# Set 1's first layer with tokens on partitions, and h put in order through VectorE's blocks and rows of out

**Trace summary.** How to read it: one execution, slowest core, us unless ns; L and a number is a source line. 1 busy time by engine, 2 the same in 40 slices (tenths; PEclk the granted TensorE clock), 3 DMA queues, 4 the chain that set the end, 5 groups by cost and what they waited for, 6 DMA issues and landing times.

```text
span 115.1 us, 1984 instructions
## 1 busy us (share of the span) xinstructions
PE 110.7 (96%) x591; PEld 97.9 (85%) x591; DVE 63.1 (55%) x148; ACT 49.8 (43%) x106; POOL 23.2 (20%) x76
## 2 busy tenths in 40 slices
PE   6899999999999999999999999999999999999990
PEld 6799888888888889999999888888888889999980
DVE  3677964686497757459594444342242243425531
ACT  4094575745767572435443172422342242333220
POOL 5686000520000041241632007000000000020240
PEclk9999999999999999999999999999999999999999
DMA  2899994994232542002234234100000000001102
GB/s 90 255 340 320 296 213 76 238 285 136 57 66 61 128 101 79 18 0 76 60 92 131 57 95 129 49 0 0 0 6 0 0 0 0 0 0 46 48 6 91
DMA packets 17932, 10.48 MB, mean 91 GB/s; under 512 B 9986, under 2 KB 17282, under 8 KB 17922
## 3 DMA queue, kind: packets, MB, share of 16 engines
q1 hardware_dynamic: 17634, 10.10, 33.0%
q10 hardware_dynamic: 288, 0.26, 0.7%
HBM read 8.26 MB, written 2.10 MB: 90 GB/s over the span
## 4 chain that ended last, share of the span: by engine, by line
PE 54%; issue 34%; POOL 5%; DVE 2%; POOLq 2%; ACT 1%; DVEq 0%
PE y_ps L681 4%; PE y_ps L680 4%; PE y_ps L679 4%; PE gate_ps L625 4%; PE gate_ps L627 4%; PE gate_ps L631 4%; PE up_ps L625 4%; PE up_ps L631 4%; PE up_ps L627 4%; POOL out_sb L392 3%; PE gate_ps L566 2%; PE up_ps L641 1%; PE up_ps L640 1%; PE gate_ps L641 1%; PE gate_ps L640 1%
## 5 line engine op out<-in xcount | busy, mean ns | idle before, releaser
L856 DVE TENSOR_TENSOR sg<-up_ps,sg 128x512 f32<-128x512 f32 x16 | 11.1, 692 | 25.9 <-PE up_ps L642 22.0
L470 ACT ACTIVATE hT_hi<-sg 128x512 fp32r<-128x512 f32 x16 | 10.1, 630 | 22.8 <-DVE sg L856 22.8
L679 PE MATMUL y_ps<-wdx,hT_hi 128*128 128x320 f32 (+1 forms) x64 | 19.8, 309 | 0.0
L680 PE MATMUL y_ps<-wdx,hT_hi 128*128 128x320 f32 (+1 forms) x64 | 19.7, 307 | 0.0
L681 PE MATMUL y_ps<-wdx,hT_lo 128*128 128x320 f32 (+1 forms) x64 | 19.7, 308 | 0.0
L382 POOL COPY ad_grp<-ad_raw 128x128 f32 x32 | 9.5, 338 | 45.3 <-DVE wdx L842 34.8
L464 ACT ACTIVATE sg<-gate_ps 128x512 f32<-128x512 f32 x16 | 9.6, 599 | 10.1 <-PE gate_ps L642 7.8
L860 DVE TENSOR_TENSOR hT_lo<-sg,hT_hi 128x512 fp32r<-128x512 f32 x16 | 10.9, 682 | 4.9 <-ACT hT_hi L470 4.9
L392 POOL TENSOR_TENSOR out_sb<-out_sb,x_tok 128x256 f32<-128x256 f32 x7 | 5.2, 738 | 41.0 <-ACT out_sb L482 41.0
L680 PEld LDWEIGHTS y_ps<-wdx,hT_hi 128*128 128x128 f32 x64 | 12.1, 188 | 0.1
L679 PEld LDWEIGHTS y_ps<-wdx,hT_hi 128*128 128x128 f32 x64 | 12.0, 188 | 0.1
(11 more groups left out here) (134 smaller groups left out, 205.0 us busy)
## 6 DMA issues: line engine op xcount, KB each, us to landing
w_raw<-in_Wg SPq DMA_DIRECT2D x4, 256.0 KB, 4.4
w_raw<-in_Wu SPq DMA_DIRECT2D x4, 256.0 KB, 4.8
b_raw<-in_B_all SPq DMA_DIRECT2D x8, 128.0 KB, 4.3
w_raw<-in_Wd SPq DMA_DIRECT2D x2, 512.0 KB, 5.6
bd_raw<-in_B_all SPq DMA_DIRECT2D x32, 32.0 KB, 1.7
out_dram<-x_blk SPq DMA_DIRECT2D x32, 32.0 KB, 1.6
x_tok<-out_dram SPq DMA_DIRECT2D x8, 128.0 KB, 2.2
out_dram<-out_sb SPq DMA_DIRECT2D x8, 128.0 KB, 1.7
```

Of the source, the lines that this page charges most:

```text
L470: act.activation(hT_hi[:, j % KK], sg[:, j % 2], ACT.Copy).then_inc(hT_hi_ready, 1)
L679: pe.matmul(ps, hT_hi[:, t, group(g)], hi, start=(start and t == ts[0]), stop=False, skip_group_check=True)
L680: pe.matmul(ps, hT_hi[:, t, group(g)], lo, start=False, stop=False, skip_group_check=True)
L856: dve.tensor_tensor(sg[:, j % 2], up_ps[j % 2][:], sg[:, j % 2], ALU.mult).then_inc(h_ready, 1)
```

**Starting point.**

| what | value |
|---|---|
| time, median of 3 | 117.36 us (116.6 to 117.49) |
| the profiled execution | 116.94 us, span 115.1 us |
| PE busy | 110.7 us (96%), 591 matmuls |
| PEld busy | 97.9 us (85%) |
| DVE busy | 63.1 us (55%) |
| ACT busy | 49.8 us (43%) |
| POOL busy | 23.2 us (20%) |
| granted TensorE clock | 0.998 |
| DMA packets, bytes | 17932, 10.48 MB |

**Reference program.**

```python
# x [32, 32, 256]; idx [32], one adapter (0..7) for each sample
x = x + einsum('bct,bcd->bdt', x, w0[idx])            # conditional layer: 32 x 32 mix of tokens
lin(v, W, A, B) = v @ W + (v @ A[idx]) @ B[idx]       # rank 16, own adapter of each sample
h = silu(lin(x, Wg, Ag, Bg)) * lin(x, Wu, Au, Bu)     # 256 -> 1024
out = x + lin(h, Wd, Ad, Bd)                          # 1024 -> 256
```

**Change tried.** Set 0's first layer stays. In set 1 each group of 128 tokens is taken by itself, tokens on partitions and 512 hidden units as columns, in two parts i per group (8 parts, `PARTS`). The rank part uses the own rows of B of the group's 4 samples (4 x 2 x 16 = 128 rows: every rank twice, once against B's high part and once against its rest), gathered from DRAM for each group; the second layer of groups 1 to 4 comes between the groups (`AHEAD`). h then has tokens on partitions. For seven of the eight parts it is brought to hidden units on partitions by VectorE's 32 by 32 blocks, a write to rows of `out` and a read back; the last is transposed on TensorE.

```diff
+    AHEAD = {GU: 1, GU + 1: 2, GU + 2: 3, GU + 3: 4}
+            def gather_b(g):                         # on SyncE's queue
+                    sp.wait_ge(b_grp_ready, 2 * (g - GU))
+                for s in range(SG):
+                    rows = B_all[bass.ds(ns[s], 1), :, 0:2 * I].rearrange("a r i -> (a r) i")
+                    sp.dma_start(b_rows[s * C:(s + 1) * C], rows).then_inc(b_grp_in, 16)
+            def write_h(i):
+                sp.wait_ge(h_blk_ready, i + 1)
+                if i >= 2:
+                    sp.wait_ge(h_in[i - 2 if i < PARTS - 2 else i - 1], 16 * SG)
+                for a in range(SG):
+                    sp.dma_start(h_rows(i)[:, :, a * C:(a + 1) * C],
+                                 h_blk(i)[a * C:(a + 1) * C].rearrange("p (b j) -> p b j", j=C)).then_inc(h_out[i], 16)
+            def read_h(i):
+                sp.wait_ge(h_out[i], 16 * SG)
+                if i >= 2:
+                    sp.wait_ge(hT_lo_ready, KK + i - 1)
+                for b in range(SG):
+                    sp.dma_start(h_back[b * C:(b + 1) * C, i % 2],
+                                 h_rows(i).rearrange("i (t b) n -> b i t n", b=SG)[b]).then_inc(h_in[i], 16)
...
             for g in range(GU, G):                   # SyncE, set 1
+                i = Q * (g - GU)
+                if g + 2 < G:
+                    gather_b(g + 2)
+                write_h(i)
+                store(AHEAD[g])
+                if g == GU:
+                    gather_bd(G - 1)
+                read_h(i)
+                if i + 1 < PARTS - 1:
+                    write_h(i + 1)
+                    read_h(i + 1)
...
-            def rank_in_of_set1():                   # 12 matmuls of 512 columns
+            def rank_in_own(g):
+                for k in range(K):
+                    pe.matmul(ps, xs_hi[:, k, group(g)], a_hi[:, :, k], start=(k == 0), stop=False)
+                    pe.matmul(ps, xs_hi[:, k, group(g)], a_lo[:, :, k], start=False, stop=False)
+                    mm = pe.matmul(ps, xs_lo[:, k, group(g)], a_hi[:, :, k], start=False, stop=(k == K - 1))
+            def main_own(i, m):
+                if i >= 2:
+                    pe.wait_ge((silu_ready, h_ready)[m], KK + i - 1)
+                else:
+                    pe.wait_ge(x1_blk_ready, G)
+                for k in range(K):
+                    pe.matmul(ps, xs_hi[:, k, group(g)], w_hi[:, m, ts, k], start=(k == 0), stop=False)
+                    pe.matmul(ps, xs_hi[:, k, group(g)], w_lo[:, m, ts, k], start=False, stop=False)
+                    pe.matmul(ps, xs_lo[:, k, group(g)], w_hi[:, m, ts, k], start=False, stop=False)
+            def ranks_own(i, m):
+                rows = b_grp[g % 2][:, m, q * I // Q:(q + 1) * I // Q].rearrange("p (c n t) -> p c t n", t=T, n=P)
+                pe.matmul(ps, xt_hi[:, m, group(g)], rows, start=False, stop=False)
+                pe.matmul(ps, xt_lo[:, m, group(g)], rows, start=False, stop=True
+                          ).then_inc((gate_done, up_done)[m], 1)
+            def turn_last():
+                for t in range(QT):
+                    mm = pe.transpose(hT_last_ps[:, t], sg[:, (PARTS - 1) % 2, t * P:(t + 1) * P], ident[:])
...
+            for g in range(GU, G):                   # TensorE, set 1
+                i = Q * (g - GU)
+                if g > GU:
+                    rank_in_own(g)
+                second_layer(AHEAD[g])
                 if g == GU:
-                    main(KK, 0)
-                    main(KK, 1)
-                    rank_out(g - 1)
-                    ranks_of_first(KK)
-                    for j in range(KK + 1, J):
-                        tile(j)
-                    down(g, range(KK)).then_inc(down_done, 1)
+                    rank_in_own(g)
+                main_own(i, 0)
+                main_own(i, 1)
+                rank_out(AHEAD[g])
+                ranks_own(i, 0)
+                ranks_own(i, 1)
+                for m in range(2):
+                    main_own(i + 1, m)
+                    ranks_own(i + 1, m)
+            second_layer(G - 3)
+            turn_last()
+            second_layer(G - 2)
...
+            def b_rest_group(g):                     # VectorE; ScalarE rounds the same 2 x 1024 columns
+                for m in range(2):
+                    dve.scalar_tensor_tensor(out=b_grp[g % 2][:, m], in0=b_rows[:, m * I:(m + 1) * I], scalar=is_lo[:],
+                                             in1=b_grp[g % 2][:, m].bitcast(F32), op0=ALU.mult, op1=ALU.add
+                                             ).then_inc(b_grp_ready, 1)
+            def h_turn(i):
+                dve.wait_ge(h_ready, KK + i + 1)
+                if i >= 2:
+                    dve.wait_ge(h_out[i - 2], 16 * SG)
+                dve.transpose(h_blk(i), sg[:, i % 2]).then_inc(h_blk_ready, 1)
...
+            b_rest_group(GU)                         # VectorE, set 1
+            rank_place(0)
+            rank_lo(0)
+            for g in range(GU, G):
+                x1_lo(g)
+            ad_rest(2)
+            bd_rest(2)
+            for g in range(GU, G):
+                x1_turn(g)
+            first_own = adapters(ENG.DVE, GU)
+            for g in range(GU, G):
+                d, i = AHEAD[g], Q * (g - GU)
+                rank_place(d)
+                if g == GU:
+                    rx_place(g, first_own)
+                rank_lo(d)
+                if g == GU:
+                    rx_rest(g)
                 if g + 1 < G:
-                    ad_rest(g + 1)
+                    b_rest_group(g + 1)
+                hidden(KK + i)
+                h_turn(i)
+                ad_rest(d + 2)
+                bd_rest(d + 2)
+                if g > GU:
+                    back_lo(i - 2)
+                hidden(KK + i + 1)
+                if i + 1 < PARTS - 1:
+                    h_turn(i + 1)
                 if g + 1 < G:
+                    rx_place(g + 1, adapters(ENG.DVE, g + 1))
+                    rx_rest(g + 1)
+                if g > GU:
+                    back_lo(i - 1)
```

More of the change, by code:

```diff
@@ L47, in cond_resid_kernel @@
     AD_AT = [6, 7]
-    L0_AFTER = {0: (4, 5), 1: (6, 7)}
-    RANKS_AFTER = 2
+    Q = 2
+    QT = KK // Q
+    PARTS = Q * (G - GU)
+    AHEAD = {GU: 1, GU + 1: 2, GU + 2: 3, GU + 3: 4}
     with ExitStack() as ctx:
@@ L107, in cond_resid_kernel @@
         xd = sb("xd", [P, SG, 2, R])
+        rx = sb("rx", [P, 2, SG, 2, R])
+        rxT = sb("rxT", [P, 2, P])
         xdT = sb("xdT", [P, P])
@@ L182, in cond_resid_kernel @@
         y_done = sem("y_done")
+        b_grp_in = sem("b_grp_in")
+        b_grp_hi_ready = sem("b_grp_hi_ready")
+        b_grp_ready = sem("b_grp_ready")
+        xa_done = sem("xa_done")
+        rx_ready = sem("rx_ready")
+        rxT_ready = sem("rxT_ready")
+        rx_hi_ready = sem("rx_hi_ready")
+        rx_lo_ready = sem("rx_lo_ready")
+        rx_zero_ready = sem("rx_zero_ready")
+        ident_ready = sem("ident_ready")
+        h_blk_ready = sem("h_blk_ready")
+        h_out = [sem(f"h_out{i}") for i in range(PARTS - 1)]
+        h_in = [sem(f"h_in{i}") for i in range(PARTS - 1)]
+        h_turned = sem("h_turned")
         out_ready = sem("out_ready")
@@ L208, in group @@
             return slice((g % GU) * P, (g % GU + 1) * P)
-        x1T_banks = [y_ps[0], y_ps[1], spare_ps, side_ps] + [gate_ps[g % 2] for g in range(GU, G)]
+        x1T_banks = [y_ps[0], y_ps[1], spare_ps, side_ps] + [gate_ps[0], gate_ps[1], up_ps[0], up_ps[1]]
         def x1T_ps(g):
@@ L216, in cond_resid_kernel, with h_blk, h_rows, part_cols @@
         idx_ps = up_ps[1][:, 0:S]
+        b_rows = b_raw[:].rearrange("p c m i -> p (c m i)")
+        b_grp = [table[:].rearrange("p m t n -> p m (t n)") for table in (b_hi, b_lo)]
+        h_back = x1_blk[:].rearrange("p g b j k -> p (g b j k)").rearrange("p (i t n) -> p i t n", i=2, t=QT)
+        def h_blk(i):
+            return xt[:, i % 2].rearrange("p m t -> p (m t)")
+        def h_rows(i):
+            z = i % 2 if i < PARTS - 2 else 1
+            return out.rearrange("(z s) c d -> z (s c d)", z=G // 2)[GU // 2 + z].rearrange(
+                "(i b n) -> i b n", i=C, n=P)
+        def part_cols(q):
+            return slice(q * QT, (q + 1) * QT)
+        def xa_ps(g):
+            return (spare_ps, side_ps)[g % 2][:, 0:2 * P]
+        hT_last_ps = spare_ps[:].rearrange("p (t n) -> p t n", t=QT)
         def xt_ps(h):
@@ L281, in gather_bd @@
                     sp.dma_start(bd_raw[s * C:(s + 1) * C, g % GU], rows).then_inc(bd_in[g % GU], 16)
+            def gather_b(g):
+                if g == GU:
+                    sp.wait_ge(b_hi_ready, KK)
+                    sp.wait_ge(b_lo_ready, KK)
+                else:
+                    sp.wait_ge(b_grp_ready, 2 * (g - GU))
+                _, ns = nc.values_load_multi_w_load_instructions(
+                    idx_i[0:1, SG * g:SG * (g + 1)], engines=[ENG.SP], min_val=0, max_val=N - 1,
```

(224 more changed lines are left out.)

55 lines of the change are left out of this document (19 added, 36 removed).

**Forecast.** The prediction took TensorE to bound the kernel: 117.4 - 3.1 (work saved) + 6 (wait for part 6) + 0.5 (VectorE) = 120.8 us. It stated 120.6 us, range 114.5 to 126.

**After the run.** Change in run time: +27.3%.

| kernel | time, median | runs | span of the profiled execution |
|---|---|---|---|
| before | 117.23 us | 4 | 115.1 us |
| changed | 149.47 us (147.9 to 150.34) | 4 | 146.1 us |

The ratio is 1.273 (95% interval 1.267 to 1.279): the change costs 32 us where 3.4 us were forecast. The run of 150.34 us was slow and stays out of the ratio.

A forecast was written before the change was run, and what follows sets the result against it.

The forecast's parts named there:

- TensorE bounds the kernel and loses 3.1 us: Set 1: TensorE's matmuls run without a gap; 16 fewer save 3.7 us, four added transposes cost under 0.6 us.
- a rank matmul costs 0.23 us: Set 1's first layer on TensorE: each rank matmul of 512 columns was counted at 0.23 us, two replacing three.
- the queue is held 6.3 us by a part: DRAM path of h: write 4.4 us, read issues 1.9 us; two parts and a gather over 14 us against TensorE's 12.
- seven parts and two gathers come to 51 us after part 0 is turned: Set 1's queue: parts, gathers (3.8 us), last landing (2.2) and split (1.4) take about 51 us; TensorE wants part 6 after 45.
- TensorE waits about 6 us, once, near the end: After group 6's second layer, TensorE waits about 6 us for part 6 of h.
- VectorE delays the start by up to 1 us: Two added VectorE operations of 1024 columns ahead of the turns `main_own` needs: wait up to 1 us, entered as 0.5.
- its own sum of 120.8 us: Whole kernel: 117.4 us, less 3.1 on TensorE, plus 6 waiting for h, plus 0.5 for VectorE.

**Why the prediction missed.**

The main cause of the 32 us: set 1 now hangs on 72 more transfers, 56 for seven parts of h written and read and 16 for four gathers of B, which one engine (SyncE) issues in order with its waits in between, and it can't keep up. A part is h of one group of 128 tokens for 512 hidden units. Taken away one after another, the way of h through DRAM gives back 17.5 us (149.5 to 132.0), reading B's rows side by side in place of every second element 1.9 us (to 130.1) and the gathers 14.4 us (to 115.7, where before has 117.1). The shares depend on the order: the gathers taken away first give 12.8 us (to 136.7), and the side by side rows alone nothing (149.6 us).

Point by point:

- That TensorE bounds the kernel and loses 3.1 us: right as to the work. With transfers and stride away the kernel took 115.7 us and TensorE was busy 108.3 us instead of 110.7, with 1.2 us of new waiting.
- That a rank matmul costs 0.23 us: wrong in size. With B's rows read at every second element they were 0.43 to 0.46 us apart, about 7 us over 32 of them; read side by side 0.23 us. It did not matter for the time, since TensorE waited anyway: made fast, they left the time at 149.6 us. TensorE's holes grew by 6.2 us, of which 4.6 us came behind the first of these matmuls. The Trainium skill, "SBUF — State Buffer", section "Door 1: The DMA port swizzle", says that two accesses to the same line of 16 bytes give full bandwidth, and that with fp32 one can stride by 4 elements for free; for this moving operand in fp32r with a step of 2 the runs measured the opposite, and the measurement decides.
- That the queue is held 6.3 us by a part, and falls behind a TensorE that makes two in 12 us: right in kind and nearly in size. Measured were 6.8 us by part, 13.6 us for two even with no gather in the queue. The write with its landing took 4.2 us and not 4.4: its issues took 0.65 us each and not 0.47, but a transfer landed in 2.2 us and not 3.0. The four issues of the read took 2.5 us and not 1.9.
- That seven parts and two gathers come to 51 us after part 0 is turned, where TensorE wants part 6 after 45 us: this is the step that failed most. Measured were 69.9 us from part 0 turned (66.2 us) to the end of part 6's split (136.1 us). The forecast began the queue's work when part 0 was turned, as if the queue were free, and counted nothing but whole parts and the issues of gathers behind it.
  - The start, 9.5 us: the first write of h began only at 75.7 us. The first gather had landed at 50.0 us, and ScalarE and VectorE round its rows (2.2 and 2.5 us) ahead of the turns of x. So the writes of x began at 59.8 us, and the reads and the next gather filled the queue up to 75.7. With no gathers the writes of x began at 55.5 us and the first write of h at 69.0.
  - What came behind it, 9.4 us: 60.4 us in place of 51. Seven parts at 6.8 us for 6.3 are 3.5 us of it. Part 0 took 9.3 us, as a store and a gather of B_down's rows stood between its write and its read. Part 2 took 9.8 us: a gather of B stood ahead of its write, whose issues ended at 96.8 us, and the read could begin only at 100.5. These two are 5.5 us. The write of part 6 waited until part 5 was read, 1.6 us. Only one of the two gathers fell into this stretch, 1.9 us less.
- That TensorE waits about 6 us, once, near the end: wrong in number and total. The last hole was 5.2 us, but there were ones of 7.7 and 3.7 us before it, and TensorE itself had part 6 ahead of it only 64.8 us after part 0 was turned. The two earlier holes come from the order of ScalarE and VectorE, in which the split of a part that nobody needs yet stands ahead of ranks that TensorE needs at once. The prediction asked when TensorE needs a part, not which instructions stand behind the wait for it.
- No term was set for the clock. After holes of 2.75 to 7.7 us the granted clock was 0.50 for 2.8 to 5.5 us, about 5 us in all by an estimate from the spacing of the matmuls. The kernel without transfers had a mean of 0.998.
- That VectorE delays the start by up to 1 us: 3.4 us (holes of 2.75 and 0.69 us), of which all but 1.2 us went with the gathers.
- The forecast of 120.6 us lies 0.2 us under its own sum of 120.8 us, with no term for it.

Putting the reads of h on another engine's instruction stream (GpSimd's) brought 11 us (149.5 to 138.4) with the same bytes, though the reads landed no sooner (2.5 us for 2.4). The Trainium skill, "DMA: Bandwidth & Descriptors", section "Issuing engines are not separate DMA queues", says that starting DMAs on several engines saves only the time that the sequencer takes to initiate them, which is usually small. This case fits the first half, but here that time and the waits in it were the limit: a part's round trip held the engine 6.8 us, of which 5.2 us were issues and 1.6 us a wait for a landing.

What stays open: transfers away with the strided rows kept was not run, so the 7 us that they would cost a kernel bound by TensorE is an estimate from the spacing of the matmuls. The reads issued by GpSimd also went in other packets (896, where SyncE's queue lost 4032); that the order of waits gave the 11 us is what the timeline and the unchanged landing times say, and was not tried with a second engine whose packets are the same. The late start was seen to shrink without gathers (69.0 for 75.7 us), but a kernel with only the start moved was not run.

**What to carry to other kernels.**

Lay a queue out as an engine: sum its issues and the waits for landings that stand in it, over everything that it carries in that stretch, and start the sum when the transfers ahead of it are through, not when the data is ready. When an operand will come late, look at what stands behind the wait for it in each in-order engine; that is where the stall shows first. A saving of 3 us on the bounding engine doesn't pay for a path of seven round trips of 6.8 us unless the path keeps pace.

**What the runs showed of the hardware.**

- A fp32r moving operand of 512 columns read at every second element took TensorE 0.43 to 0.46 us per matmul, side by side 0.23 us; at the granted clock of 0.50 the strided ones stayed at 0.45 to 0.47 us while contiguous ones went to 0.43 us, so two slowdowns of the same size did not add up.
- Four issues of 64 KB in runs of 128 bytes took SyncE 2.62 us, four of 32 KB in runs of 256 bytes 1.88 us.
- TensorE's granted clock was 0.50 for 2.8 to 5.5 us after holes of 2.75 us and more in the changed kernel.
- The same 28 reads of 64 KB took 4032 packets of the queue when SyncE issued them and 896 when GpSimd did, and landed in 2.4 and 2.5 us.
